# 16-head attention with row maxima over pairs of PSUM banks, two banks for the scores, and new places of the steps in a unit

### What is the reference?

```python
B, S, D = x.shape
H = 16; hd = D // H                       # 16 heads of 16 columns
q = (x @ Wq.T + bq).reshape(B, S, H, hd).transpose(0, 2, 1, 3)
k = (x @ Wk.T + bk).reshape(B, S, H, hd).transpose(0, 2, 1, 3)
v = (x @ Wv.T + bv).reshape(B, S, H, hd).transpose(0, 2, 1, 3)
q = _apply_rope(q, cos, sin)
k = _apply_rope(k, cos, sin)
scores = softmax(einsum('bhqd,bhkd->bhqk', q, k) / sqrt(D), axis=-1)
out = einsum('bhqk,bhkd->bhqd', scores, v)
x = layernorm(x + out.transpose(0, 2, 1, 3).reshape(B, S, D) @ Wo.T)
```

### Which lines change?

The six banks for scores and maxima are shared out anew: two pairs of banks for the row maxima, two single banks for the scores, where both had three. The two matmuls of a row's 1024 keys fill one pair, and one reduction over both banks (axes X and Y, 128x1024) writes the row's maximum, so the join of two halves is gone. The row-maximum matmuls wait for the reduction two pairs back, a score matmul waits for the exponential of the block two back where it was three. The reductions now wait for max_lo where they overwrite maxima that it still reads. The places in `AT` are new.

```diff
--- before.py
+++ after.py
@@ -51,11 +51,11 @@
 
 
 AT = {
-    "split_hi": 0.32, "split_lo": 0.66, "out_transpose": 0.88, "x_transpose": 0.96,
-    "max_hi": 4.27, "qk_project": 4.65, "out_project": 5.96, "max_lo": 6.05,
-    "stack": 6.8, "values": 7.75, "v_project": 10.07, "divide": 10.51,
-    "divide_apply": 11.73, "norm_stats": 11.96, "rope_cos": 13.84, "norm_mean": 14.68,
-    "max_rows": 18.73, "rope_sin": 19.48, "rope": 19.95, "norm_apply": 20.21,
+    "split_hi": 0.32, "out_transpose": 1.06, "x_transpose": 1.6, "split_lo": 1.65,
+    "qk_project": 4.14, "stack": 6.8, "values": 7.75, "v_project": 9.73,
+    "out_project": 9.82, "max_hi": 9.91, "rope_cos": 10.15, "norm_stats": 11.03,
+    "divide": 12.08, "divide_apply": 12.86, "norm_mean": 14.98, "rope_sin": 16.32,
+    "max_lo": 17.14, "max_rows": 19.01, "rope": 19.39, "norm_apply": 31.47,
 }
 
 
@@ -159,8 +159,8 @@
             return s
 
         psum = ctx.enter_context(nc.psum_tensor("a_psum", [P, 8, HALF], F32))
-        max_banks = [psum[:, k, :] for k in range(3)]
-        score_banks = [psum[:, 3 + k, :] for k in range(3)]
+        max_pairs = [psum[:, 2 * k:2 * k + 2, :] for k in range(2)]
+        score_banks = [psum[:, 4 + k, :] for k in range(2)]
         value_bank = psum[:, 6, :]
         misc_bank = psum[:, 7, :]
         misc_half = misc_bank.bitcast(F16)
@@ -181,8 +181,7 @@
         v_ones = sb("a_v_ones", [P, 2, T, H1, VW])
         source = sb("a_source", [P, 2, 2, GRP, LANE], F16)
         stacks = sb("a_stacks", [P, G, 2, GRP // 2, S], F16)
-        row_max = sb("a_row_max", [P, 2, GRP, T])
-        row_joined = sb("a_row_joined", [P, GRP, TH])
+        row_max = sb("a_row_max", [P, GRP, T])
         max_terms = sb("a_max_terms", [P, GRP, MAXR, TH], F16)
         max_row = sb("a_max_row", [GRP * MAXR * TH, P], F16)
         ident_h = sb("a_ident_h", [P, P], F16)
@@ -213,7 +212,6 @@
         lo_done = sem("a_lo_done")
         dropped_done = sem("a_dropped_done")
         rest_done = sem("a_rest_done")
-        max_joined = sem("a_max_joined")
         max_hi = sem("a_max_hi")
         max_lo = sem("a_max_lo")
         max_scores = sem("a_max_scores")
@@ -252,6 +250,7 @@
             stack_m = [s.m for s in steps if s.kind == "stack"]
             max_m = [s.m for s in steps if s.kind == "max_rows"]
             stack_ready = {}
+            lo_count = {}
             rows_ready = {}
             rows = 0
             for s in steps:
@@ -260,6 +259,10 @@
                     s.rows_need = rows_ready.get((s.slot, s.c // T), 0)
                 if s.kind == "stack":
                     stack_ready[s.slot] = s.m + 1
+                if s.kind == "row_max":
+                    s.lo_need = lo_count.get(s.t // TH, 0)
+                if s.kind == "max_lo":
+                    lo_count[s.half] = s.n + 1
                 if s.kind == "max_rows":
                     rows += 16 * GRP
                     rows_ready[s.slot, s.half] = rows
@@ -328,10 +331,10 @@
                         if s.kind == "row_max":
                             if s.stack_need:
                                 pe.wait_ge(misc_taken, s.stack_need)
-                            if s.n >= 3:
-                                pe.wait_ge(max_taken, s.n - 2)
+                            if s.n >= 4:
+                                pe.wait_ge(max_taken, s.n // 2 - 1)
                             rows, pair = rows_of(s.j, STACK)
-                            pe.matmul(max_banks[s.n % 3], stacks[rows, s.slot, 0, pair, s.t * P:(s.t + 1) * P],
+                            pe.matmul(max_pairs[s.n // 2 % 2][:, s.part, :], stacks[rows, s.slot, 0, pair, s.t * P:(s.t + 1) * P],
                                       stacks[rows, s.slot, 1, pair, s.part * HALF:(s.part + 1) * HALF],
                                       start=True, stop=True).then_inc(max_scores, 1)
                         if s.kind == "max_rows":
@@ -341,13 +344,13 @@
                         if s.kind == "scores":
                             if s.rows_need:
                                 pe.wait_ge(max_row_stored, s.rows_need)
-                            if s.n >= 3:
-                                pe.wait_ge(probs_ready, s.n - 2)
+                            if s.n >= 2:
+                                pe.wait_ge(probs_ready, s.n - 1)
                             half, t = s.c // T, s.c % T
                             rows, pair = rows_of(s.j, STACK + MAXR)
                             k_rows = stacks[rows, s.slot, 1, pair, t * P:(t + 1) * P]
                             q = stacks[rows, s.slot, 0, pair, half * HALF:(half + 1) * HALF]
-                            pe.matmul(score_banks[s.n % 3], k_rows, q, start=True, stop=True).then_inc(scores_ready, 1)
+                            pe.matmul(score_banks[s.n % 2], k_rows, q, start=True, stop=True).then_inc(scores_ready, 1)
                         if s.kind == "values":
                             t = s.c % T
                             pe.wait_ge(probs_ready, GRP * (s.n + 1))
@@ -394,7 +397,7 @@
                             act.wait_ge(scores_ready, s.n + 1)
                             if s.n >= 2 * GRP:
                                 act.wait_ge(values_done, s.n // GRP - 1)
-                            act.activation(probs[:, s.n % (2 * GRP)], score_banks[s.n % 3], ACT.Exp,
+                            act.activation(probs[:, s.n % (2 * GRP)], score_banks[s.n % 2], ACT.Exp,
                                            scale=float(INV_SCALE)).then_inc(probs_ready, 1)
                         if s.kind == "values" and s.c % T == T - 1:
                             half = s.c // T
@@ -421,25 +424,25 @@
                             dve.wait_ge(misc_filled, s.m + 1)
                             dve.tensor_tensor(v_ones[:, s.par, s.t, :, 0:HD1], heads(misc_bank[:, 0:D], H1),
                                               heads(bias[:, 2 * D:3 * D], H1), ALU.add).then_inc(misc_taken, 1)
-                        if s.kind == "row_max":
+                        if s.kind == "row_max" and s.part:
                             dve.wait_ge(max_scores, s.n + 1)
-                            dve.tensor_reduce(row_max[:, s.part, s.j, s.t:s.t + 1], max_banks[s.n % 3], AX.X, ALU.max, negate=True)\
+                            if s.lo_need:
+                                dve.wait_ge(max_lo, s.lo_need)
+                            dve.tensor_reduce(row_max[:, s.j, s.t:s.t + 1], max_pairs[s.n // 2 % 2], AX.XY, ALU.max, negate=True)\
                                .then_inc(max_taken, 1)
                         if s.kind == "max_hi":
-                            if s.m:
-                                dve.wait_ge(max_taken, s.m)
+                            if s.m > 1:
+                                dve.wait_ge(max_taken, s.m // 2)
                             if s.n:
                                 dve.wait_ge(misc_filled, max_m[s.n - 1] + 1)
                             tiles = slice(s.half * TH, (s.half + 1) * TH)
                             if s.n:
                                 dve.wait_ge(max_lo, s.n)
-                            dve.tensor_tensor(row_joined[:], row_max[:, 0, :, tiles], row_max[:, 1, :, tiles], ALU.min)\
-                               .then_inc(max_joined, 1)
-                            dve.wait_ge(max_joined, s.n + 1)
-                            dve.tensor_scalar(max_terms[:, :, 0, :], row_joined[:], 1.0 / LIFT, None, ALU.mult).then_inc(max_hi, 1)
+                            dve.tensor_scalar(max_terms[:, :, 0, :], row_max[:, :, tiles], 1.0 / LIFT, None, ALU.mult).then_inc(max_hi, 1)
                         if s.kind == "max_lo":
                             dve.wait_ge(max_hi, s.n + 1)
-                            dve.scalar_tensor_tensor(max_terms[:, :, 1, :], row_joined[:], 1.0 / LIFT, max_terms[:, :, 0, :], ALU.mult, ALU.subtract)\
+                            tiles = slice(s.half * TH, (s.half + 1) * TH)
+                            dve.scalar_tensor_tensor(max_terms[:, :, 1, :], row_max[:, :, tiles], 1.0 / LIFT, max_terms[:, :, 0, :], ALU.mult, ALU.subtract)\
                                .then_inc(max_lo, 1)
                         if s.kind == "divide":
                             dve.wait_ge(misc_filled, s.m + 1)
```

### Where does the old version spend its time?

The page is one execution under the profiler, slowest core; times in us unless marked ns, Lnnn a source line. Parts: engine busy times, 40 slices in busy tenths (PEclk is TensorE's granted clock), DMA queues, the critical chain, the costliest instruction groups (busy, mean ns, idle before and its releaser), DMA issues. The chain is left out here.

```text
span 4549.8 us, 90285 instructions
## 1 busy us (share of the span) xinstructions
PE 4252.5 (93%) x28864; PEld 2609.7 (57%) x28864; DVE 3504.6 (77%) x8105; ACT 3096.2 (68%) x7001; POOL 2216.6 (49%) x3211
## 2 busy tenths in 40 slices
PE   6999999999999995799999999996699999999997
PEld 2323232333323222578888888885478878878886
DVE  3898988889898992577777777774578888888886
ACT  1687777777787884477676776764467677676764
POOL 5545455454545420455455455541455555555552
PEclk7999999999999997899999999998899999999999
DMA  1000000000000002000000000001100000000000
GB/s 33 11 11 21 10 22 9 25 15 17 14 19 12 11 13 66 17 16 15 20 17 15 21 16 18 17 16 40 36 19 25 22 27 24 22 26 23 28 19 26
DMA packets 112623, 95.02 MB, mean 21 GB/s; under 512 B 20312, under 2 KB 109996, under 8 KB 112172
## 3 DMA queue, kind: packets, MB, share of 16 engines
q1 hardware_dynamic: 102668, 86.08, 6.4%
q10 hardware_dynamic: 9504, 3.16, 0.3%
HBM read 55.13 MB, written 25.17 MB: 18 GB/s over the span
## 5 line engine op out<-in xcount | busy, mean ns | idle before, releaser
L426 DVE TENSOR_REDUCE a_row_max<-a_psum 128x1 f32<-128x512 f32 x2048 | 1304.2, 681 | 94.9 <-PE a_psum L334 80.5
L397 ACT ACTIVATE a_probs<-a_psum 128x512 f32<-128x512 f32 x2048 | 1130.7, 605 | 350.1 <-PE a_psum L350 347.2
L334 PE MATMUL a_psum<-a_stacks 48*128 48x512 f16 x2048 | 682.9, 387 | 8.6 <-DVE a_row_max L426 7.2
L350 PE MATMUL a_psum<-a_stacks 50*128 50x512 f16 x2048 | 650.6, 382 | 17.5 <-ACT a_probs L397 14.8
L357 PE MATMUL a_psum<-a_probs,a_v_ones 128*17 128x512 f32 x4096 | 539.0, 598 | 0.0
L350 PEld LDWEIGHTS a_psum<-a_stacks 50*128 50x128 f16 x2048 | 151.5, 93 | 643.2 <-issue 542.0
L1034 ACT ACTIVATE l_probs<-l_probs,l_neg_max 128x256 f32<-128x256 f32 (+1 forms) x1024 | 496.3, 489 | 0.3 <-DVE l_neg_max L1104 0.3
L1214 POOL TENSOR_TENSOR l_work_a<-l_work_a,l_work_b 128x512 f32<-128x512 f32 x256 | 392.9, 1535 | 186.5 <-DVE l_work_a L1094 170.0
L1027 ACT COPY l_probs_t<-l_psum 128x512 f32<-128x512 f32 (+1 forms) x512 | 284.7, 556 | 287.3 <-PE l_psum L939 282.5
L1104 DVE CUSTOM_DVE_ANT_0 l_probs<-l_psum,l_mask 128x256 f32<-128x256 f32 (+1 forms) x1024 | 355.0, 403 | 161.0 <-PE l_psum L930 159.8
L1206 POOL TENSOR_TENSOR l_inv_norm<-l_clipped,l_exponent 128x16 f32<-128x16 f32 x128 | 375.7, 2935 | 10.7
(11 more groups left out here) (146 smaller groups left out, 9813.4 us busy)
## 6 DMA issues: line engine op xcount, KB each, us to landing
l_x<-x_scratch SPq DMA_DIRECT2D x128, 128.0 KB, 4.9
a_x_in<-x SPq DMA_DIRECT2D x8, 1024.0 KB, 5.5
a_x_res<-x SPq DMA_DIRECT2D x8, 1024.0 KB, 5.4
x_scratch<-a_x_out SPq DMA_DIRECT2D x64, 128.0 KB, 1.7
x_scratch<-l_x_out SPq DMA_DIRECT2D x64, 128.0 KB, 4.3
l_x_in<-x_scratch SPq DMA_DIRECT2D x64, 128.0 KB, 4.6
out<-l_x_out SPq DMA_DIRECT2D x64, 128.0 KB, 1.7
l_normed<-l_y SPq DMA_DIRECT2D x128, 63.5 KB
```

The costliest lines, as they stand in the source:

```text
L334: pe.matmul(max_banks[s.n % 3], stacks[rows, s.slot, 0, pair, s.t * P:(s.t + 1) * P], stacks[rows, s.slot, 1, pair, s.part * HALF:(s.part ...
L350: pe.matmul(score_banks[s.n % 3], k_rows, q, start=True, stop=True).then_inc(scores_ready, 1)
L397: act.activation(probs[:, s.n % (2 * GRP)], score_banks[s.n % 3], ACT.Exp, scale=float(INV_SCALE)).then_inc(probs_ready, 1)
L426: dve.tensor_reduce(row_max[:, s.part, s.j, s.t:s.t + 1], max_banks[s.n % 3], AX.X, ALU.max, negate=True)\
```

### How fast was the old version?

| | before |
|---|---|
| time, median of 3 runs | 4546.92 us (4542.14 to 4552.56) |
| the profiled execution: time, span | 4551.6 us, 4549.8 us |
| busy share of the span, whole kernel | PE 93%, DVE 77%, ACT 68%, POOL 49% |
| busy in 1000 to 1200 us, all attention | PE 191.15, DVE 179.24, ACT 152.52, POOL 102.40 us |
| granted TensorE clock there | 1.00 |

### Did it help?

The kernel now needs 3.0% more time.

The changed kernel takes 4688.36 us, the median of 4 runs (4675.14 to 4693.73), where the kernel before takes 4547.85 us in the same comparison: a ratio of 1.0305, with a 95% interval of 1.0281 to 1.0330. It is slower by 140.5 us.

What follows compares the result with a forecast made beforehand. Two attention loops were held to bind nearly alike, with TensorE and ScalarE's ending last: 4547 us plus 77 for the longer score wait, less some 5 in the first unit, about 4619; predicted 4615 us, range 4520 to 4690.

Steps and rivals of the forecast that it cites:

- the loop of TensorE and ScalarE would end last, and not VectorE: Attention: the TensorE and ScalarE loop, 2.58 us a chunk, ends last, so VectorE's saving mostly becomes waiting.
- a chunk with little side work goes from 2.58 to 3.06 us: Attention: with two score banks the fourth score waits for the second exponential, 0.48 us later; values and next chunk move too.
- side work inside the longer wait would leave a third of the 0.48 us: Attention: new places put much of a mean chunk's 0.68 us side work inside the wait; about 0.15 us remains, +77 us over 512 chunks.
- VectorE would save about 150 us by the pairs: Row-maximum reductions: one of 1024 columns saves a fixed cost of about 0.15 us, about 150 us over 1024 pairs; joins go too.
- The strongest other side: Attention: VectorE, 90% busy, paces chunks, new places hide the bank wait, half of 150 us comes through: 4470 us; faster 0.25.
- the first unit would gain 5 us by the pairs: First unit of the attention, with maxima and no scores: some 5 us taken off the forecast loss.

### Why the prediction had the direction and missed the size

The forecast was 4615 us, 68 more than before (its own sum gives 4619); 140.5 us more were measured.

**The main cause.** The change is slower because the scores have two banks in place of three. That alone made the kernel 221 us slower (4770.84 us, 4549.9 beside it, ratio 1.0502). With two banks the fourth score of a chunk waits for the chunk's second exponential instead of its first, and TensorE, which works in order, holds the product with the values and the next chunk's first score behind it. The loop of a chunk of four scores is: 0.42 us from the first score to its exponential, 1.09 us for two exponentials, 0.13 us to the fourth score, 0.43 us to the values, 0.98 us to the next first score, 3.05 us in all; 3.06 us is measured in the changed kernel and 2.58 us in the one before, where one exponential fewer is in the loop. The other two parts of the change give some of it back. With the new places of the steps added to the two score banks the kernel takes 4721.78 us, 49 less, and with the pairs of maximum banks added to that it is the changed kernel, 33 less. What each part gives depends on the other: taken out of the changed kernel the new places cost 106 us (4794.76 us), and without them the pairs gave nothing back.

**That the loop of TensorE and ScalarE would end last, and not VectorE: right.** With each exponential over 256 of its 512 columns the changed kernel fell to 4580.09 us, though in the changed kernel ScalarE is busy for only 877 of 1200 us. An engine busy 73% of the time can stand in the loop that sets the pace.

**That a chunk with little side work goes from 2.58 to 3.06 us: right,** to 0.01 us, and it is 3.06 or 3.07 us in all four kernels with two score banks and whole exponentials, pairs or not, old places or new.

**That side work inside the longer wait would leave a third of the 0.48 us, 0.15 us a chunk, +77 us in all: this is the step that failed, by its size.** Between the first and the last score the change costs 136.5 us, 0.27 us a chunk, over half of the 0.48. The forecast looked at a mean chunk, with 0.68 us of side work, but side work is lumpy. The attention has 32 units of 16 chunks each, cut here at the starts of the products with the values. Fourteen units with projections lose 32.5 us, 0.15 us a chunk, as estimated. Thirteen units with output projections lose 48.1 us, 0.23 us a chunk. Four units with neither lose 38.2 us, 0.60 us a chunk, and the last unit 17.7 us. Inside the units it is the same: a chunk that already had a projection of queries and keys (4.72 us) pays 0.12 us, while one with only a stack transpose goes from 2.58 to 3.23 us. That transpose stands between the third and the fourth score, where it used to be hidden by the wait for the first exponential, and now adds 0.28 us behind it.

**The last unit was not in the forecast.** It has no maxima to compute, so TensorE is less busy, and there the clock fell in the profiled execution (the last section): its last 15 chunks take 55.4 us, 37.7 us before. In the two kernels with two score banks and the old places, where the clock stayed full, they take 44.3 us, so about 11 of the 17.7 us are the clock's, an estimate.

**That VectorE would save about 150 us by the pairs: too much.** A reduction of 1024 columns takes 1221 ns, two of 512 columns 1362 ns, which is 144 us over 1024 pairs. But reductions that follow each other at once overlap: two single ones take 1.28 us where one takes 0.68, so the second starts 0.60 us behind the first; two pairs take 2.35 us where one takes 1.22, so 1.13 us apart. By these starts a pair saves 0.07 us, 72 us in all, an estimate; the busy time of the reductions fell by 65 us, from 1304.2 to 1239.1, and VectorE's by 79 us in all, from 3504.6 to 3425.4 us. The Trainium skill, page "VectorE: DVE Perf Modes", section "The TRN2 errata", gives 120 cycles plus one per column (without a perf mode) at 0.96 GHz from PSUM to SBUF. An estimate from that page is 125 ns saved a pair; the trace has 141 ns by durations, and 0.07 us by the starts of reductions that follow at once.

**The strongest other side, that half of VectorE's saving comes through: false even with three score banks.** With reductions of 448 in place of 512 columns in the kernel before, VectorE was busy for 128 us less and the time fell by 20 us. The step read 90% busy as a pace; but the reductions of a chunk take 2.56 us there, and the loop of TensorE and ScalarE, which a faster VectorE leaves as it is, 2.58 us.

**That the first unit would gain 5 us by the pairs: wrong in sign.** With maxima alone to compute, the first score comes 4.2 us later. The first product with the values starts at 129.4 to 132.1 us in the five kernels with single maximum banks, and at 136.2 to 138.5 us in the three with pairs, whatever the places. TensorE's granted clock is 0.50 there, 1.2 GHz, from 80 to 122 us, and a pair comes free only as a whole. From 100 to 122 us VectorE is busy for 18.84 us, 21.78 before. Both engines wait for each other there, in the changed kernel:

```profile
99.83 4.78 DVE L431 TENSOR_REDUCE a_row_max<-a_psum 128x1 f32<-128x1024 f32 x4 [0.71 <-PE a_psum L337]
...
101.21 2.14 PE L337 MATMUL a_psum<-a_stacks 48*128 48x512 f16 x4 [0.93 <-DVE a_row_max L431]
```

Three score banks together with two pairs of maximum banks weren't tried: with the value bank and the shared one that is nine banks. The Trainium skill, page "PSUM — Partial Sum Buffer", section "Specifications (TRN2)", states eight banks of 512 fp32 values per partition, and this kernel holds all eight as 512-column banks. So what the pairs are worth beside an untouched score loop stays open; the 20 us that 128 us less of VectorE's work bought with three score banks are the nearest measurement.

### What carries over to other kernels?

Before a buffer is taken from one ring for another, write down the loop that runs through each: which instruction waits for whose end, and what stands behind it in an in-order queue. Dropping one score bank put one more exponential (0.49 us) into a 2.58 us loop and cost 221 us; the shorter work of VectorE bought back 33 of them. A longer wait can be filled by moving side work into it (49 us here with single maxima, 106 with pairs), but size it for each kind of chunk and not for the mean one, since a chunk without side work pays in full, and one whose side work stands behind the wait pays more than that. Places that help at one wait can cost time at another (42 us with three banks).

### What did the runs show of the hardware that was not expected?

In the last unit of the changed kernel, which has scores but no maxima, the granted TensorE clock fell from 2.4 to 1.2 GHz. Stretches of the kernel after (start:end, length, PE busy, granted clock, DMA share, GB/s):

```profile
1845.00:1855.00 10.00, 8.48 (x46) 1.00 0.04 15
1855.00:1862.00 7.00, 6.16 (x37) 1.00 0.07 21
1862.00:1866.00 4.00, 3.12 (x16) 0.84 0.00 0
1866.00:1876.00 10.00, 9.65 (x32) 0.50 0.04 13
...
1886.00:1895.00 9.00, 8.65 (x28) 0.50 0.05 16
```

The engine was busy for 8.48 of 10 us and 6.16 of 7 us before it fell, and the clock did not come back while the unit lasted. The product with the values took 1.91 us in place of 1.05, and two chunks with an output projection took 5.77 us each, where one at full clock took 3.11:

```profile
1865.28 1.91 PE L360 MATMUL a_psum<-a_probs,a_v_ones 128*17 128x512 f32 x8
```

In the kernel before the clock stayed at full level to the end of that unit, with 8.89 to 9.68 us busy in each of its stretches of 10 or 11 us. Yet with two score banks alone it stayed full too, at 8.25 to 9.00 of 10 us. With two score banks, the new places and single maximum banks it fell in the same unit, at 1899.0 us, after 5.28 of 7 us busy, and came back 6.8 us later. So what tips the clock here stays open.
